# New issue tables for a fused Mamba and mixture-of-experts block: side pieces, PSUM banks, drive rules and last iteration placed anew

**Trace summary.** The page is one execution under the profiler, slowest core; times in us unless marked ns, Lnnn a source line. Parts: engine busy times, 40 slices in busy tenths (PEclk is TensorE's granted clock), DMA queues, the critical chain, the costliest instruction groups (busy, mean ns, idle before and its releaser), DMA issues. The chain is left out here.

```text
span 1171.8 us, 16894 instructions
## 1 busy us (share of the span) xinstructions
PE 926.3 (79%) x5128; PEld 694.6 (59%) x5128; DVE 1027.9 (88%) x953; ACT 894.5 (76%) x1363; POOL 752.4 (64%) x444
## 2 busy tenths in 40 slices
PE   6657858888877878789888888778787898886778
PEld 4456554746556555656657475565556566575567
DVE  1688999899999998999989899899999999898964
ACT  5775747979777986988779787779869887787643
POOL 1486676865678566775677656785667756766520
PEclk9777879899989999799988999899997999987899
DMA  4344344335354435444343353544344443444300
GB/s 176 116 123 132 119 144 144 120 98 163 119 152 123 133 116 144 129 121 138 110 145 128 99 163 115 150 127 131 116 141 130 125 136 110 143 128 127 99 28 10
DMA packets 82520, 145.58 MB, mean 124 GB/s; under 512 B 8880, under 2 KB 17328, under 8 KB 82352
## 3 DMA queue, kind: packets, MB, share of 16 engines
q1 hardware_dynamic: 82480, 145.08, 40.6%
HBM read 141.90 MB, written 3.15 MB: 124 GB/s over the span
## 5 line engine op out<-in xcount | busy, mean ns | idle before, releaser
L1481 POOL TENSOR_TENSOR drive<-du,b_sb 128x1024 f32<-128x1024 f32 x240 | 587.2, 2470 | 314.3 <-DVE hc L1134 263.5
L1119 DVE TENSOR_TENSOR_SCAN state<-decay,drive 128x1024 f32<-128x1024 f32 x256 | 579.6, 2277 | 38.4 <-ACT decay L833 25.7
L833 ACT ACTIVATE decay<-delta,amat 128x510 f32<-128x510 f32 x480 | 309.4, 681 | 87.0 <-DVE state L1119 85.9
L1134 DVE TENSOR_TENSOR hc<-state,c_sb 128x2048 f32<-128x2048 f32 x120 | 323.8, 2699 | 9.7 <-PE yT L461 9.7
L461 PE MATMUL yT<-wt,hc 128*128 128x128 f32 x1920 | 267.4, 301 | 52.2 <-DVE hc L1134 52.2
L461 PEld LDWEIGHTS yT<-wt,hc 128*128 128x128 f32 x1920 | 248.6, 157 | 82.0 <-DVE hc L1134 52.6
L559 PE MATMUL bank<-h2T,wt 128*128 128x512 f32 x224 | 125.4, 669 | 39.4 <-DVE acc L1174 22.6
L410 PE MATMUL bank<-hT,wconv 128*128 128x512 f32 x256 | 126.8, 646 | 10.9 <-ACT u L762 10.9
L565 PE MATMUL bank<-wt,g 128*128 128x128 f32 x896 | 109.7, 280 | 13.0 <-ACT g L911 12.4
L565 PEld LDWEIGHTS bank<-wt,g 128*128 128x128 f32 x896 | 105.1, 195 | 21.6 <-ACT g L911 20.5
L833 ACT ACT_TABLE_LOAD x77 | 98.8, 1283 | 1.3
(11 more groups left out here) (212 smaller groups left out, 1195.6 us busy)
## 6 DMA issues: line engine op xcount, KB each, us to landing
b_sb<-bc_rows SPq DMA_DIRECT2D x256, 256.0 KB, 3.8
c_sb<-bc_rows SPq DMA_DIRECT2D x256, 256.0 KB, 3.6
wt<-wpack SPq DMA_DIRECT2D x1, 2304.0 KB, 11.2
x_in<-x_l SPq DMA_DIRECT2D x8, 256.0 KB, 3.8
x<-x_l SPq DMA_DIRECT2D x7, 256.0 KB, 2.9
out_l<-acc SPq DMA_DIRECT2D x7, 256.0 KB, 3.0
bc_rows<-xdbl SPq DMA_DIRECT2D x16, 64.0 KB, 2.4
wt<-wpack SPq DMA_DIRECT2D x1, 966.0 KB, 6.2
```

Of the source, the lines that this page charges most:

```text
L833: nc.scalar.activation(seqs(decay, r)[:, k, :, here], delta[:, d, k, :].rearrange("p (b t) -> p b t", b=CB)[:, :, here], ACT.Exp, scale=am ...
L1119: nc.vector.tensor_tensor_scan(state[:, n % SB, :][:, rng], decay[:, n % DRING, :][:, rng], drive[:, r, :][:, rng], 0.0, ALU.mult, ALU.add ...
L1134: nc.vector.tensor_tensor(hc[:, n % HB:n % HB + 2], state[:, n % SB:n % SB + 2, :].rearrange("p j (k c) -> p j k c", k=ND), c_sb[:, n % CR ...
L1481: nc.gpsimd.tensor_tensor(seqs(drive, r), du[:, d].rearrange("p k (b t) -> p k b t", b=CB), b_sb[:, r, :].rearrange("p (b t) -> p b t", b= ...
```

**Old kernel.**

- median of 3 runs: 1176.26 us (1174.2 to 1176.9)
- the profiled execution's own time: 1173.59 us
- span of the profile: 1171.8 us
- VectorE busy: 1027.9 us, 88%
- TensorE busy: 926.3 us, 79%
- ScalarE busy: 894.5 us, 76%
- GpSimd busy: 752.4 us, 64%

**Computes.**

```python
def _mamba_dir(x, inW, convW, convB, xpW, dtW, dtB, Alog, Dp, outW):   # d_inner 256, d_state 16, 4 taps
    xz = jnp.einsum('bld,ed->ble', x, inW)
    xi, z = jnp.split(xz, 2, axis=-1)
    xc = causal_depthwise_conv(xi, convW) + convB
    u = jax.nn.silu(xc)
    x_dbl = jnp.einsum('bld,ed->ble', u, xpW)
    dt, Bm, Cm = jnp.split(x_dbl, [dt_rank, dt_rank + d_state], axis=-1)
    delta = jax.nn.softplus(jnp.einsum('blr,dr->bld', dt, dtW) + dtB)
    A = -jnp.exp(Alog)
    def step(h, ins):                                                   # over the 256 tokens
        d_t, B_t, C_t, u_t = ins
        dA = jnp.exp(d_t[:, :, None] * A)
        h = h * dA + (d_t * u_t)[:, :, None] * B_t[:, None, :]
        return (h, jnp.einsum('bdn,bn->bd', h, C_t))
    ...
    y = (y + u * Dp) * jax.nn.silu(z)
    return jnp.einsum('bld,od->blo', y, outW)

sa, ca, ga, sb, cb, gb = (silu(c) @ wmod) in six parts                  # ga, gb kept at least 0.25 from zero
h = layernorm(x) * (1 + ca) + sa
x = x + ga * 0.5 * (mamba_f(h) + flip(mamba_b(flip(h))))
h = layernorm(x) * (1 + cb) + sb
logits = h @ router_w.T; topk_vals, topk_idx = top_k(logits, 2); weights = softmax(topk_vals)
out_all[e] = gelu(h @ w1[e]) @ w2[e]                                    # all 8 experts
x = x + gb * sum(weights * out_all[topk_idx])
```

**Modification.** Nothing is computed in another way, and no instruction of the calculation is added or left out. The tables are new: where behind the steps a piece stands, which bank it fills, which drives are held back and by which rule, and the tables of the last iteration. ScalarE's table loads are not written in the kernel but follow from the order of its functions. (`gr0` to `gr3` are done only in the first iteration.)

```diff
-PE_SIDE = {0: "convB0/1 ybB0/0 convB1/1 ybB1/0", 1: "out/0 xdB/1 attT/0 dtB0/1 dtB1/0", 2: "zB0/0", 5: "zB1/1 ln2T/1", 7: "ln1T/0", 9: "gr0/0 hid0a/1 router/0 hid0b/0 deB0/1 deB1/0 gr1/0", 10: "hid1a/1", 11: "hid1b/0", 12: "eo0/0 eo1/1 gr2/0 hid2a/0", 16: "gr3/1 hid2b/1 ybF0/0 ybF1/0 convF0/1 convF1/0 zF0/1 zF1/0", 17: "xdF/1 hid3a/0", 18: "hid3b/1", 21: "dtF0/1 dtF1/0", 22: "eo2/1 eo3/0 hid4a/1 hid4b/0 hid5a/1 hid5b/0", 25: "eo4/1", 26: "eo5/0 deF0/1 deF1/0 hid6a/1 hid6b/0 hid7a/1 hid7b/0 eo6/1 eo7/0"}
-ACT_SIDE = {1: "gbnow", 3: "uB0", 4: "yB0 uB1 yB1", 6: "att xdB dtB0 dtB1", 7: "spBexp", 8: "xn2", 9: "zB0 zB1", 10: "xn1", 11: "mod2 mod1 uDB gr0", 12: "raw0a spBadd raw0b spBln", 13: "deB0 gapexp", 14: "deB1 gr1 gelu0 gelu1a gelu1b", 16: "gr2 comb0", 18: "raw2a gr3 raw2b", 19: "yF0 gelu2 yF1", 21: "uF0 uF1 zF0 zF1", 23: "xdF gelu3a gelu3b", 24: "dtF0 dtF1", 25: "spFexp", 26: "spFadd", 27: "uDF raw4a raw4b gelu4 gelu5a gelu5b", 29: "spFln", 30: "deF0", 31: "deF1 raw6a raw6b gelu6 gelu7a gelu7b"}
+PE_SIDE = {0: "convB0/1 ybB0/0 convB1/0 ybB1/1", 1: "out/0 xdB/1 attT/0 dtB0/1 gr0/1 dtB1/0", 2: "zB0/0", 4: "zB1/0 ln2T/1", 8: "hid0a/1", 9: "ln1T/0 router/1", 11: "hid0b/0 deB0/1 deB1/0 hid1a/1 gr1/0 gr2/1 hid1b/0", 12: "hid2a/0 gr3/1", 13: "eo0/1", 14: "eo1/0", 16: "hid2b/0 ybF0/1 ybF1/0 convF0/1 convF1/0 zF0/1 zF1/0 xdF/1 hid3a/0", 19: "hid3b/1", 21: "dtF0/1 dtF1/0", 23: "eo2/1 eo3/0 hid4a/1 hid4b/0 hid5a/1 hid5b/0", 24: "eo4/1 eo5/0 deF0/1 deF1/0 hid6a/1 hid6b/0", 25: "hid7a/1", 26: "hid7b/0 eo6/1", 27: "eo7/0"}
+ACT_SIDE = {3: "yB0", 4: "gbnow uB0 uB1 yB1", 6: "att xdB uDB dtB0 dtB1 spBexp", 8: "zB0 xn2 zB1", 9: "gr0 spBadd mod2", 10: "xn1 raw0a", 12: "mod1 spBln raw0b", 13: "gapexp deB0", 14: "deB1 gelu0 gelu1a gelu1b", 16: "gr1 raw2a gr2 comb0 gr3", 18: "raw2b", 19: "yF0 gelu2 yF1", 21: "uF0 uF1 zF0 zF1", 22: "xdF", 23: "gelu3a gelu3b", 24: "dtF0", 25: "dtF1 spFexp uDF", 27: "raw4a raw4b gelu4 gelu5a spFadd gelu5b", 28: "spFln", 29: "deF0", 30: "deF1 raw6a raw6b gelu6 gelu7a gelu7b"}
 DVE_PRE = {1: "gateB", 17: "gateF"}
-DVE_SIDE = {3: "ln1", 5: "res", 10: "route", 14: "recip", 16: "comb1", 25: "comb2 comb3", 27: "comb4", 28: "comb5", 31: "comb6 comb7"}
-POOL_SIDE = {5: "finish", 8: "root", 12: "gap", 15: "duB weigh", 31: "duF"}
-BESIDE = {0: "2+", 1: "2", 2: "3+", 3: "2", 4: "3", 5: "3+", 6: "1", 7: "2", 8: "3", 9: "2", 11: "3+", 12: "2", 13: "2", 14: "3+", 16: "1+", 18: "2+", 19: "2", 20: "1+", 22: "1+", 23: "2", 24: "3", 26: "1", 28: "1", 31: "3"}
+DVE_SIDE = {4: "ln1", 5: "res", 10: "route", 14: "recip", 16: "comb1", 25: "comb2 comb3", 26: "comb4", 27: "comb5", 30: "comb6", 31: "comb7"}
+POOL_SIDE = {4: "finish", 8: "root", 13: "gap", 15: "duB weigh", 30: "duF"}
+BESIDE = {0: "1", 1: "2", 2: "3", 3: "2", 5: "3", 8: "3+", 9: "3", 10: "3+", 11: "3+", 13: "3", 14: "3+", 15: "2", 18: "1+", 19: "3+", 20: "1", 21: "3+", 22: "3", 23: "3+", 24: "2+", 25: "2", 26: "2+", 27: "2", 28: "2", 30: "3", 31: "2"}
...
-ACT_LAST = {1: "gbnow", 3: "uB0", 4: "yB0 uB1 yB1", 6: "att xdB dtB0 dtB1", 7: "spBexp", 8: "xn2", 9: "zB0 zB1", 10: "spBadd", 11: "mod2 uDB", 12: "raw0a raw0b spBln", 13: "deB0 deB1 gapexp", 14: "gelu0 gelu1a gelu1b", 16: "comb0", 17: "raw2a raw2b", 18: "yF0", 20: "gelu2 yF1 gelu3a", 21: "gelu3b", 24: "raw4a", 26: "raw4b gelu4 gelu5a gelu5b", 27: "ty0", 29: "tatt0 raw6a", 30: "raw6b", 31: "txn0 gelu6 gelu7a gelu7b tmod0"}
+ACT_LAST = {2: "gbnow", 4: "yB0 uB0 yB1 uB1", 5: "att xdB", 6: "dtB0 dtB1", 7: "xn2", 8: "mod2 zB0 zB1", 9: "spBexp", 10: "raw0a spBadd spBln", 12: "gapexp raw0b", 13: "deB0", 14: "deB1 gelu0 gelu1a gelu1b uDB", 16: "comb0", 18: "raw2a", 19: "raw2b yF0", 20: "gelu2 gelu3a yF1", 22: "gelu3b", 24: "raw4a", 25: "raw4b", 26: "gelu4 gelu5a ty0", 28: "tatt0 gelu5b raw6a", 30: "raw6b txn0 gelu6 gelu7a gelu7b tmod0"}
...
-DVE_LAST = {5: "res", 10: "route", 14: "recip", 16: "comb1", 21: "comb2", 22: "comb3", 26: "comb4", 28: "comb5", 29: "tres0", 31: "comb6 tra0 comb7"}
-POOL_LAST = {5: "finish", 8: "root", 12: "gap", 15: "duB", 16: "weigh", 31: "troot0"}
+DVE_LAST = {5: "res", 8: "route", 13: "recip", 17: "comb1", 22: "comb2", 25: "comb3", 27: "comb4", 28: "tres0", 30: "comb5", 31: "comb6 tra0 comb7"}
+POOL_LAST = {4: "finish", 8: "root", 13: "gap", 15: "weigh duB", 29: "troot0"}
...
```

More of the change, by code:

```diff
@@ L61 @@
+BESIDE = {0: "1", 1: "2", 2: "3", 3: "2", 5: "3", 8: "3+", 9: "3", 10: "3+", 11: "3+", 13: "3", 14: "3+", 15: "2", 18: "1+", 19: "3+", 20: "1", 21: "3+", 22: "3", 23: "3+", 24: "2+", 25: "2", 26: "2+", 27: "2", 28: "2", 30: "3", 31: "2"}
 SP_SIDE = {5: "x_in", 7: "x1 store", 10: "rowsB", 24: "rowsF"}
-PE_LAST = {0: "convB0/1 ybB0/0 convB1/1 ybB1/0", 1: "out/0 xdB/1 attT/0 dtB0/1 dtB1/0", 2: "zB0/0", 5: "zB1/1 ln2T/1", 9: "hid0a/1 router/0 hid0b/0 deB0/1 deB1/0", 10: "hid1a/1", 11: "hid1b/0", 12: "eo0/0 eo1/1", 14: "hid2a/0", 16: "hid2b/0 ybF0/0 ybF1/1", 17: "hid3a/0", 18: "hid3b/0 eo2/1", 20: "eo3/0 hid4a/0", 21: "hid4b/0", 23: "hid5a/1", 24: "hid5b/0", 25: "tyb0/y0 eo4/0", 27: "tout0/y0 eo5/1 tatT0/y0 hid6a/0", 28: "hid6b/0 hid7a/1 tln0/y0 hid7b/0", 31: "eo6/0 trt0/y0 eo7/1 th00/0"}
@@ L66 @@
-ACT_LAST = {1: "gbnow", 3: "uB0", 4: "yB0 uB1 yB1", 6: "att xdB dtB0 dtB1", 7: "spBexp", 8: "xn2", 9: "zB0 zB1", 10: "spBadd", 11: "mod2 uDB", 12: "raw0a raw0b spBln", 13: "deB0 deB1 gapexp", 14: "gelu0 gelu1a gelu1b", 16: "comb0", 17: "raw2a raw2b", 18: "yF0", 20: "gelu2 yF1 gelu3a", 21: "gelu3b", 24: "raw4a", 26: "raw4b gelu4 gelu5a gelu5b", 27: "ty0", 29: "tatt0 raw6a", 30: "raw6b", 31: "txn0 gelu6 gelu7a gelu7b tmod0"}
+PE_LAST = {0: "convB0/1 ybB0/0 ybB1/0 convB1/1 out/0 xdB/1 attT/0 dtB0/1 dtB1/0", 2: "zB0/0 ln2T/1", 4: "zB1/1", 7: "router/1 hid0a/1", 8: "deB0/1", 10: "hid0b/0 deB1/0", 11: "hid1a/1 hid1b/0 eo0/0", 13: "eo1/1", 16: "hid2a/0 hid2b/1 ybF0/0 ybF1/1 hid3a/0 hid3b/0 eo2/1", 20: "eo3/0", 21: "hid4a/1 hid4b/1", 22: "hid5a/1", 24: "tyb0/1", 25: "hid5b/0 tout0/1 eo4/y0 hid6a/1 eo5/0 tatT0/1 hid6b/1", 26: "hid7a/1 hid7b/y0 tln0/1 eo6/y0 trt0/1", 27: "eo7/0", 30: "th00/0"}
```

**Estimate beforehand.** VectorE, busy 88% of the span, was taken to set the pace, with its idle time and stretched products left to win. Terms 8 + 4 - 2 = 10 us, drives 0, gave 1166 us, range 1148 to 1185 us.

**Effect.** New time over old: 0.992, so faster.

The new kernel took 1167.0 us (median of 4 runs, 1165.52 to 1170.01) against 1175.29 us for the old one: ratio 0.992, 95% interval 0.9898 to 0.9943. Run again later beside other kernels it took 1165.43 us against 1177.42 us, ratio 0.9888 (0.9854 to 0.9922). So it is 0.8 to 1.1% faster, 9 to 13 us.

A forecast was written before the change was run, and what follows sets the result against it.

The forecast's parts named there:

- 8 us from ScalarE's table loads: ScalarE: 13 fewer table loads, about 17 us; a third of the scans' 25.7 us wait for decays comes back, 8 us.
- 4 us from a wait for TensorE: VectorE's copy of the router's result: second modulation two steps earlier should end its 7.3 us wait; counted as 4 us.
- nothing from the drives: Drives colliding with VectorE's products, about 49 us lost; 25 drives under rule instead of 24; taken as 0, give or take 12.
- 2 us lost in the last iteration: Last iteration: Gelus ahead of the last exponentials add one more return there, costing about 2 us.
- The other side: Looser drives lengthen the mean product 0.15 us (18 us), saved loads vanish in ScalarE's slack: 1184 us; slower by over 0.2%: 0.30.

**Why the forecast came out right although its terms did not.**

The forecast was 1166 us, the time is 1167.0, and 1165.4 when measured again. The direction and the size of the whole are right. The sum behind it was 8 us from ScalarE's table loads, 4 us from a wait for TensorE, nothing from the drives and 2 us lost in the last iteration. As separate terms these do not hold.

**The main cause: the new order and the new drive rules work only together.** The order is where the side pieces stand and which banks they fill; the drive rules say which of GpSimd's multiplications (drives) are held back. "Loads away" means that both backward Silus share one pair of table loads, 14 loads fewer in 7 iterations, with the first copy of y ahead of them. All numbers are ratios to the kernel before, with 95% intervals.

| order of pieces | pair of loads | drive rules | ratio |
|---|---|---|---|
| old | away | old | 1.0008 (0.9994 to 1.0022) |
| old | kept | new | 1.0019 (0.9999 to 1.0039) |
| old | away | new | 1.0044 (1.0026 to 1.0063) |
| new | put back, behind the copy of y | new | 1.008 (1.0061 to 1.01) |
| new | away | old | 1.0072 (1.0044 to 1.01) |
| new | away | new | 0.992 (0.9898 to 0.9943), again 0.9888 (0.9854 to 0.9922) |

Among the four kernels with the loads away, the new order alone makes the kernel 0.6% slower, the new rules alone 0.4%, and both together 0.9 to 1.2% faster. (The two with the new order also have the new last iteration, worth 1 to 5 us by the ratios.) The traces show why the rules pay only there. With the new order and the old rules, VectorE waited 24.5 us for drives, 15.9 of it in five waits, one in each looped iteration, behind a multiplication of delta by u that was slowed to 4.4 or 4.5 us by the product beside it; with the new rules these five waits are gone, the drives cost 7.6 us of waiting, VectorE's idle time as a whole falls by 26 us, and the products become only 14 us longer. In the old order no such wait exists (9.3 us for drives in all); there the new rules make the products 20 us longer and the idle time only 15 us shorter, 13 of them in the waits for decays.

**"ScalarE has slack, a third of the loads' 17 us comes back": not borne out as a share.** The count was nearly right, 12 loads fewer instead of 13. The two backward Silus under one pair of loads were rightly read as the place where the loads fall. In the new kernel one more pair of loads behind step 3, 18 us of ScalarE in 7 iterations, made it 19 to 23 us slower (1185.01 us): VectorE's waits for decays and drives rose by 17 to 23 us. In the old kernel one pair less left the time at 1176.9 us, since ScalarE's own idle time grew by 19 us. What the forecast lacked was that a load's price depends on what stands around it: with the pair put back, ScalarE idled 4.96 us for TensorE's y, then came the two loads, and the scan behind them waited 2.23 us. In the old kernel the pair stood ahead of the copy of y, that copy hardly ever waited (2.6 us in all), and the decay was done 2.25 us before its scan. Taking the pair away put the copy in front, which then waited 23.7 us in all and ate what the loads had freed. So the two runs do not price the same pair in two orders, and what the fewer loads add to the new kernel over the old kernel's own placement stays open. The page ScalarE: Activation LUTs of the Trainium skill, section "What ACT_TABLE_LOAD costs", gives about 1283 ns for the load and about 1380 ns for a drain with every switch; the trace agrees on the first, and shows no drain here: in the kernel with the pair put back a load starts at 737.37 us, runs for 1.28 us, and the exponentials start at 738.67, 0.02 us later.

**"4 us from waits for TensorE": the wait named went, the sum did not.** The router's copy waited 1.7 us where it had waited 7.3, and the residual 0.7 instead of 6.8, as forecast. That the second modulation, two steps earlier, did it is not shown: with the new drive rules alone in the old order the same two waits fell to 2.8 and 0.9 us. And the wait for the experts' outputs grew from 15.9 to 22.8 us, and that ahead of the gate product from 5.6 to 10.7. Of 11.7 us won 12.0 were lost again, so the term of 4 us measured about zero.

**"Drives: nothing, give or take 12 us, since the new rules may collide with the products as often as the old ones": right on the product, wrong on the rules.** The mean length of VectorE's product did not move (2.699 to 2.694 us), and this hid two opposite effects. With the old rules in the new order the mean product is shorter, 2.574 us, and yet the kernel takes 1182.8 us, because VectorE waits 24.5 us for drives instead of 7.6, and 32.5 us for decays instead of 20 to 26. The rules trade waits for collisions. The forecast priced only the collisions, and only one side of the trade. About half of the rules' worth sits in steps 9 to 16: with the old rules there alone the kernel takes 1176.3 us. The trace shows how: the multiplication of delta by u comes up 0.05 us after a product, takes 4.44 us where it takes 2.37 in the new kernel, and a scan waits 3.13 us for the drive behind it.

**"2 us lost in the last iteration": the count right, the loss not seen in the time.** With the last iteration's tables as before, the new kernel has two table loads fewer, as forecast, and takes 1168.4 us, no less. In the traces the new last iteration is 3 to 7 us longer than in that run (137.8 and 141.7 against 135.0 us), and the stretch behind it 3 us shorter (106.0 against 109.2).

**The other side, 1184 us by longer products and loads lost in slack, was a real case.** It is nearly what the old order does with the new rules and without the loads: 1181.7 us, with the mean product at 2.879 us, 0.18 us longer. Whether the new order would escape it could not be read from the tables or the old trace. That the total came out right was in good part luck. No term stood for what the new order costs by itself, 0.6% against the old order with the same rules and loads, nor for what the new rules win in it, 1.5 to 1.9%; the two had opposite signs, and what was left is near the sum of terms that did not hold.

What stays open is what the fewer loads contribute, and where 5 to 9 us of the gain sit that the timed runs have and the profiled ones have not.

**What to carry to other kernels.**

When several tables of an issue order are laid out together, their terms do not add: price a removed instruction by what stands in its place and what waits behind it, not by its length or a share of it. A mean product length that stays put can hide a trade between collisions and waits, so read both, the length of the instruction that collides and the idle time before the one that is fed. An engine's idle total tells little about a place: ScalarE waited 70.9 us ahead of its decays in the new kernel, and 18 us of loads put behind the wait for y still cost 19 to 23 us. And a part put back must stand exactly where it stood before, or the run prices the new place and not the part.

**What the runs showed of the hardware.**

In these traces a GpSimd multiplication and VectorE's product do not slow each other gradually: the one that starts second is longer by about the rest of the first. In the new kernel, run again, GpSimd and VectorE ran:

```profile
656.10 6.97 POOL L1481 TENSOR_TENSOR drive<-du,b_sb 128x1024 f32<-128x1024 f32 x3 [3.02 <-DVE hc L1134]
```

```profile
658.68 2.29 DVE L1119 TENSOR_TENSOR_SCAN state<-decay,drive 128x1024 f32<-128x1024 f32 x1 [0.46 <-ACT decay L833]
660.89 4.33 DVE L1134 TENSOR_TENSOR hc<-state,c_sb 128x2048 f32<-128x2048 f32 x1
```

The three drives end at 663.07, 2.18 us after the product began; the product takes 4.33 us, 2.07 more than its least of 2.26. The drives are not lengthened (2.32 us each). Where the product starts first, it is the multiplication of delta by u that pays: with the old rules at steps 9 to 16, one that came 0.05 us after a product took 4.44 us, and the product its 2.27. The scan beside the drives keeps its 2.29 us, as all 256 scans of the kernel before do (2.252 to 2.292 us): it takes `decay` from PSUM, the product takes both inputs from SBUF. The Trainium skill, page SBUF — State Buffer, section "Who interferes with whom", says that a VectorE instruction with two SBUF inputs contends with a GpSimd one that reads SBUF, one with at most a single SBUF input does not (outside the two-port modes), and that issue order decides who blocks; the traces agree on all three.
